# One attention chunk of the context in float16 parts, the context copy on ScalarE, and changes at both ends of the program

## The edit

From turn 3 to turn 14, chunk 4 of the context is computed from float16 parts: ScalarE writes the high part of the probabilities (`probs_high`), VectorE subtracts it to make the low part (`probs_low`), and TensorE takes three float16 passes with `hl`, the parts of x that already exist for the scores. The chunk runs last, in the order 5, 6, 7, 4. `hl` gets two places, and `norm_x` waits for the place of two batches ago. The copy of the context moves from VectorE to ScalarE (`ctx_out`), where it stands ahead of `inner_relus`; the square of x moves behind the second pair of exponentials. At the start, the first batch of the network's second pair is computed into the joined banks `ps_b` and `ps_c`, six filling matmuls (`keep_awake`) go, and the table entries of experts 2 and 3 are made before the loop. At the end, batch 12 is turned by the DMA as the ones before it, instead of by TensorE, and one gather of wide rows stands behind the transposing DMA `turned_y`.

```diff
 # TensorE
-            def hidden_expanded(u):
-                wait(pe, s_gelu, 2 * u)
+            def hidden_expanded(u, batches):
                 pe.wait_ge(s_expand, NG * (u + 1))
...
+                if u == 0:
+                    hidden_expanded(0, (0, 1))
+                    pe.wait_ge(s_gw_rows, 2)
+                    hidden_expanded(1, (0,))
                 if u == 1:
-                    project(1, 0)
+                    wait(pe, s_gelu, 1)
+                    hidden_expanded(1, (1,))
...
-                if u == 0:
-                    keep_awake(4, ps_c[:, :])
...
-                if u == 1:
-                    h_transposes(2, 0)
-                    keep_awake(2, ps_c[:, :])
...
+            LATE = (5, 6, 7, SPLIT_CHUNK)
...
+                    last = c == (SPLIT_CHUNK if chunks == LATE else NT - 1)
+                    if in_parts(i, c):
+                        context_in_parts(i, q, c, last)
+                        continue
                     wait(pe, s_exp, 8 * i + c + 1)
...
+            def context_in_parts(i, q, c, last):
+                wait(pe, s_p_lo, i - FIRST_SPLIT + 1)
+                for n, (x_part, p_part) in enumerate(((0, 0), (1, 0), (0, 1))):
+                    for f in range(2):
+                        m = pe.matmul(ps_o[f * D:(f + 1) * D, :], hl[:, q, c, x_part * D:(x_part + 1) * D],
+                                      probs_part[:, p_part, f * HALF:(f + 1) * HALF],
+                                      start=False, stop=(last and n == 2))
+                m.then_inc(s_pv, 1)
...
-                if isinstance(i, int) and i == B1:
-                    y_transposes(B - 4, ps_c)
 # ScalarE
-                    wait(act, s_pv, 8 * (i - 1) + c + 1)
+                    wait(act, s_pv, 8 * (i - 1) + (c + 1 if c < NT // 2 else NT))
...
+            def ctx_out(b):
+                wait(act, s_pv, 8 * (b + 1))
+                wait(act, s_ctxt, b)
+                act.activation(ctx_t[:, :], ps_o[:, :], ACT.Identity).then_inc(s_ctx, 1)
+
+            def probs_high(i):
+                wait(act, s_exp, 8 * i + SPLIT_CHUNK + 1)
+                act.activation(probs_part[:, 0, :], probs[:, SPLIT_CHUNK, :], ACT.Identity).then_inc(s_p_hi, 1)
...
                 if has(0) and not begun:
                     exps(i, q, 0)
-                if has(2) and not begun:
-                    square(n1, xsq, i + 2)
+                if has(-1):
+                    ctx_out(i - 1)
                 if has(-2):
                     inner_relus(i - 2)
                 if has(0):
                     exps(i, q, 1)
+                if has(2) and not begun:
+                    square(n1, xsq, i + 2)
...
                     exps(i, q, 2)
+                if has(0) and in_parts(i, SPLIT_CHUNK):
+                    probs_high(i)
 # VectorE
             experts_to_table(0)
+            experts_to_table(CHUNK)
...
-                    experts_to_table(CHUNK)
...
+            def probs_low(i):
+                wait(dve, s_p_hi, i - FIRST_SPLIT + 1)
+                dve.tensor_tensor(probs_part[:, 1, :], probs[:, SPLIT_CHUNK, :], probs_part[:, 0, :], ALU.subtract)\
+                   .then_inc(s_p_lo, 1)
...
                     norm_y(i - 1)
-                if has(-3) and not (isinstance(i, int) and i == B1):
+                if has(0) and in_parts(i, SPLIT_CHUNK):
+                    probs_low(i)
+                if has(-3):
                     split_y(i - 3)
...
-            result(B - 4, Q2, ps_c[:, :], batch(h_all, B - 4))
-            ctx_out(B1)
             attended(B1, Q1)
+            result_turned(B - 4, Q2)
 # SyncE (DMA queue), last two turns
+                if has(-1):
+                    turned_y(i - 1)
                 if isinstance(i, int) and i == B2:
                     select_wide(1, B2)
-                if has(-1):
-                    turned_y(i - 1)
...
+            turned_out(B - 4)
```

More of the change, by code:

```diff
@@ L22 @@
+import itertools
 import math
@@ L60 @@
 LAYER_SCALE = W_SCALE * H_SCALE
+SPLIT_CHUNK = 4
+FIRST_SPLIT = 3
 WI_SCALE = 64.0
@@ L96, in tower @@
         h3_end = at("h3_end", [P, T], F32, 24 * T)
+        probs_part = at("probs_part", [P, 2, T], F16, 28 * T)
         rows_x = at("rows_x", [P, EXPANDED, PARTS * 2, NG, P], F16, 8 * T)
@@ L170, in tower @@
         y_t_end = xsq
-        hl = sb("hl", [P, NT, 2 * D], F16)
+        hl = sb("hl", [P, 2, NT, 2 * D], F16)
         hi_lo = sb("hi_lo", [P, 2, T], F16)
@@ L197, in tower @@
         ps_a = ctx.enter_context(nc.psum_tensor("ps_a", [P, HALF], F32))
-        ps_b = ctx.enter_context(nc.psum_tensor("ps_b", [P, HALF], F32))
-        ps_c = ctx.enter_context(nc.psum_tensor("ps_c", [P, HALF], F32))
+        ps_bc = ctx.enter_context(nc.psum_tensor("ps_bc", [P, T], F32))
+        ps_b, ps_c = ps_bc[:, 0:HALF], ps_bc[:, HALF:T]
         hid = (ps_o, ps_a)
@@ L244, in tower @@
         s_pv = sem("s_pv")
+        s_p_hi = sem("s_p_hi")
+        s_p_lo = sem("s_p_lo")
         s_ctx = sem("s_ctx")
@@ L303, in tower, with hidden_place @@
         Q1, Q2, Q3 = B1 % 2, B2 % 2, B3 % 2
+        def hidden_place(b):
+            if b < 2 * EXPANDED:
+                return (ps_s[:, 0, :], ps_s[:, 1, :], ps_bc[:, :], ps_s[:, 0, :])[b]
+            return ps_s[:, b % 2, :]
         def rows(quad):
@@ L371, in by_parity, with in_parts @@
             return ap[:, :].rearrange("p (j f t) -> p f j t", f=2, t=P)
+        def in_parts(i, c):
+            return c == SPLIT_CHUNK and not (isinstance(i, int) and (i < FIRST_SPLIT or i == B1))
         def over_d(ap):
@@ L400, in turned @@
                 sp.dma_start_transpose(hi_lo[:, q, :].rearrange("p (k t) -> p k t", t=P),
-                                       hl[:, :, :].rearrange("p k d -> p (k d)")).then_inc(s_hilo[q], 16)
+                                       hl[:, q, :, :].rearrange("p k d -> p (k d)")).then_inc(s_hilo[q], 16)
             def swap(b, q):
@@ L535, in low_x @@
             def low_x(b, q):
-                low(n1, xn[:, q, :], hl[:, :, 0:D], hl[:, :, D:2 * D], b)
+                low(n1, xn[:, q, :], hl[:, q, :, 0:D], hl[:, q, :, D:2 * D], b)
             def low_y(b):
@@ L576, in _ @@
             pipeline(pool, turn, *MAIN_LOOP)
+            add_low(B - 4)
             wait(pool, n2["cen"], B)
@@ L650, in hidden_expanded @@
                 for t, (w_part, x_part, v) in enumerate(terms):
-                    for quad in range(QUADS):
-                        e, f = quad // 2, quad % 2
-                        m = pe.matmul(ps_s[:, e, f * HALF:(f + 1) * HALF], w_rows[rows(quad), w_part, v, :],
+                    for e, f in itertools.product(batches, range(2)):
+                        quad = 2 * e + f
+                        m = pe.matmul(hidden_place(2 * u + e)[:, f * HALF:(f + 1) * HALF], w_rows[rows(quad), w_part, v, :],
                                       rows_x[rows(quad), u, 2 * x_part + v, :, :].rearrange("p j f -> p (j f)"),
@@ L659, in mlp_step @@
             def mlp_step(u):
+                if u == 0:
+                    hidden_expanded(0, (0, 1))
+                    pe.wait_ge(s_gw_rows, 2)
+                    hidden_expanded(1, (0,))
                 if u == 1:
-                    project(1, 0)
+                    wait(pe, s_gelu, 1)
+                    hidden_expanded(1, (1,))
                 if u == EXPANDED:
-                    pe.wait_ge(s_gw_rows, 2)
                     pe.wait_ge(s_rows, 32)
                     pe.wait_ge(s_rows_pool, 32)
-                if u < EXPANDED:
-                    hidden_expanded(u)
-                elif u < STEPS:
+                if EXPANDED <= u < STEPS:
                     wait(pe, s_gelu, 2 * u)
@@ L677, in mlp_step @@
                         m.then_inc(s_hid, 1)
-                if u == 0:
-                    keep_awake(4, ps_c[:, :])
                 if u >= 2:
                     for e in range(2):
-                        if u > 2 or e == 1:
-                            h_transposes(u, e)
+                        h_transposes(u, e)
                 if u == STEPS:
@@ L689, in mlp_step @@
                     for e in range(2):
-                        if u > 1 or e == 1:
-                            project(u, e)
-                if u == 1:
-                    h_transposes(2, 0)
-                    keep_awake(2, ps_c[:, :])
+                        project(u, e)
             for u in range(STEPS + 1):
                 mlp_step(u)
+            LATE = (5, 6, 7, SPLIT_CHUNK)
             def context(i, q, chunks):
@@ L707, in context @@
                         m = pe.matmul(ps_o[f * D:(f + 1) * D, :], xn[:, q, c * D:(c + 1) * D],
-                                      probs[:, c, f * HALF:(f + 1) * HALF], start=(c == 0), stop=(c == NT - 1))
+                                      probs[:, c, f * HALF:(f + 1) * HALF], start=(c == 0), stop=last)
                     m.then_inc(s_pv, 1)
+            def context_in_parts(i, q, c, last):
[6 more added lines that the diff above has]
```

(28 more changed lines are left out.)

## The program it belongs to

```python
# B, T, D, H = 16, 1024, 64, 128; 16 experts, one expert per 256 tokens; all float32
def _mlp(feats, W1, b1, ln_g, ln_b, W2, b2):       # the network: feats of each byte, D wide
    h = layernorm(feats @ W1 + b1) * ln_g + ln_b   # 2D wide
    return gelu(h) @ W2 + b2
def _L0_attn_ref(inputs):
    scores = einsum('bnd,bmd->bnm', inputs, inputs) / sqrt(D)
    return einsum('bnm,bmd->bnd', softmax(scores), inputs)
def _L0_ffn_ref(x, ...):
    h = relu(x @ Wi.T + bi)
    for l in range(2):
        h = relu(h @ Ws[l].T + bs[l] + h @ Wr[l, e].T + br[l, e] + h)   # e: the expert of the token's route
    return h @ Wo.T + bo

h = _mlp(spectral_features(x), ...)
h = h + _L0_attn_ref(layernorm(h))
h = h + _L0_ffn_ref(layernorm(h), ...)
return h                                             # 16 x 1024 x 64
```

## The kernel as it stood

| | |
|---|---|
| time, median of 3 runs | 340.6 us (340.39 to 340.77) |
| profiled execution | 340.0 us, span 337.8 us |
| TensorE matmul busy | 329.6 us, 98% |
| VectorE busy | 266.3 us, 79% |
| ScalarE busy | 254.5 us, 75% |
| GpSimd busy | 155.2 us, 46% |
| ScalarE exponential, 128x1024 (L967) | 1,035 ns each, x128 |
| VectorE copy of the context, 128x512 (L1336) | 683 ns, in 168 to 185.7 us |
| VectorE float32 tensor_tensor, 128x512 (L1257) | 681 ns, in 168 to 185.7 us |

### Profiler output for the unedited kernel

One profiled execution on the slowest core, in us unless ns is written; L12 is line 12 of the kernel. 1 busy time (PEld: TensorE's weight loads), 2 busy tenths in 40 slices (PEclk: granted clock), 3 DMA queues, 4 the chain that ended last, 5 costly groups with the idle time before them and its releaser, 6 DMA issues.

```text
span 337.8 us, 7329 instructions
## 1 busy us (share of the span) xinstructions
PE 329.6 (98%) x2136; PEld 137.7 (41%) x2136; DVE 266.3 (79%) x471; ACT 254.5 (75%) x496; POOL 155.2 (46%) x163
## 2 busy tenths in 40 slices
PE   6999999999999999999999999999999999999995
PEld 2333432333444344444434344444343434343553
DVE  6989898776777888888888887978788887846553
ACT  1579876677877878787979788787878787777772
POOL 6303320364554556555664647273736374614210
PEclk9999999999999999999999999999999999999999
DMA  4600420235335436353535344445443444534403
GB/s 106 227 17 1 82 45 2 40 84 95 96 65 125 96 83 135 81 116 86 124 93 115 87 112 106 109 93 125 93 112 87 114 100 119 123 108 111 99 0 93
DMA packets 76490, 31.29 MB, mean 93 GB/s; under 512 B 65766, under 2 KB 74216, under 8 KB 76344
## 3 DMA queue, kind: packets, MB, share of 16 engines
q1 hardware_dynamic: 74420, 28.36, 36.2%
q0 software_dynamic: 320, 2.38, 2.0%
q10 hardware_dynamic: 1732, 0.33, 0.4%
HBM read 2.68 MB, written 4.46 MB: 21 GB/s over the span
## 4 chain that ended last, share of the span: by engine, by line
PE 89%; DVE 3%; issue 2%; ACT 2%; SPq 2%; DMA 1%; DVEq 0%; ACTq 0%
PE ps_o L707 32%; PE ps_s L623 25%; PE ps_a L735 3%; PE ps_c L770 3%; PE ps_c L715 3%; PE ps_c L587 2%; PE ps_a L753 2%; PE ps_a L756 2%; PE ps_b L756 2%; PE ps_b L753 2%; PE ps_b L754 2%; PE ps_a L754 2%; PE ps_o L632 2%; PE ps_a L632 1%; ACT probs L947 1%
## 5 line engine op out<-in xcount | busy, mean ns | idle before, releaser
L967 ACT ACTIVATE probs<-ps_s 128x1024 f32<-128x1024 f32 x128 | 130.4, 1035 | 10.8 <-PE ps_s L623 8.3
L707 PE MATMUL ps_o<-probs,xn 128*64 128x512 f32 x512 | 118.0, 599 | 0.0
L623 PE MATMUL ps_s<-lo_hi,hi_lo 64*128 64x512 f16 x256 | 76.7, 378 | 0.0
L623 PE MATMUL ps_s<-hi_lo,lo_hi 64*128 64x512 f16 x256 | 75.8, 378 | 0.0
L527 POOL TENSOR_TENSOR lnstat<-lnstat,minus_half 128x8 f32<-128x8 f32 x31 | 60.6, 1956 | 2.4
L707 PEld LDWEIGHTS ps_o<-probs,xn 128*64 128x64 f32 x512 | 33.5, 136 | 66.7 <-issue 59.5
L1289 DVE SCALAR_TENSOR_TENSOR h_lo<-h,h_hi 128x512 f16<-128x512 f32 x56 | 48.4, 864 | 5.8
L533 POOL TENSOR_TENSOR hl<-xn,hl 128x512 f16<-128x512 f32 x16 | 18.5, 1158 | 67.1 <-DVE hl L1265 67.1
L623 PE MATMUL ps_s<-hi_lo 64*128 64x512 f16 x128 | 48.1, 376 | 0.0
L623 PE MATMUL ps_s<-lo_hi 64*128 64x512 f16 x128 | 48.1, 376 | 0.0
L1284 DVE TENSOR_SCALAR h_hi<-h 128x512 f16<-128x512 f32 x56 | 29.9, 534 | 15.8 <-ACT h L990 15.8
(11 more groups left out here) (213 smaller groups left out, 592.6 us busy)
## 6 DMA issues: line engine op xcount, KB each, us to landing
wsel<-table SPq DMA_DIRECT2D x56, 129.0 KB, 2.0
lo_hi<-hi_lo SPq DMA_DIRECT2D x32, 128.0 KB, 2.3
out_h<-y_out SPq DMA_DIRECT2D x15, 256.0 KB, 2.6
stage<-in_experts POOLq DMA_DIRECT2D x1, 2064.0 KB, 7.8
wide<-stage SPq DMA_DIRECT2D x8, 129.0 KB, 2.0
hi_lo<-hl SPq DMA_TRANSPOSE x16, 3.1
yn_t<-hl SPq DMA_TRANSPOSE x15, 3.1
y_turned<-y_part SPq DMA_TRANSPOSE x12, 3.1
```

The costliest lines, as they stand in the source:

```text
L623: m = pe.matmul(ps_s[:, c % 2, f * HALF:(f + 1) * HALF], keys[f][:, c * P:(c + 1) * P], queries[f][:, f * HALF:(f + 1) * HALF], start=(n = ...
L707: m = pe.matmul(ps_o[f * D:(f + 1) * D, :], xn[:, q, c * D:(c + 1) * D], probs[:, c, f * HALF:(f + 1) * HALF], start=(c == 0), stop=(c == ...
L967: act.activation(probs[:, c, :], ps_s[:, c % 2, :], ACT.Exp, scale=float(D) ** -0.5, accum_out=denom[:, q, c:c + 1]).then_inc(s_exp, 1)
```

## Timing with the edit

The kernel now needs 0.58% more time.

The changed kernel takes 342.5 us (median of 12 runs, 341.57 to 343.45) against 340.44 us for the kernel before in the same runs (340.06 to 342.17). The ratio is 1.0058, with a 95% interval of 1.0041 to 1.0076: slower by about 2 us, where 4 us less had been forecast. The profiled execution after is one of 343.45 us, the slowest of the 12, with a span of 341.0 us; so the two traces differ by 3.2 us of span (337.8 before), more than the medians do.

What follows compares the result with a forecast made beforehand. TensorE was taken to bound the kernel in the turns; 2.4 us there, 0.8 at the start and 0.8 at the end sum to 4.0 us less, giving 336.6 us, range 334.4 to 339.2 us.

Steps and rivals of the forecast that it cites:

- The split chunk: In the turns: three float16 passes, 0.70 us, replace a float32 chunk of 0.895; saves about 0.20 us, 2.4 in 12 turns.
- The extra work on ScalarE and VectorE: In the turns: ScalarE at 16.0 us in 18 and VectorE at 15.7 both fit below TensorE's 17.6.
- The start: Third gelu, put at 19.92 us, can come some 2 us earlier; busy VectorE gives part back, leaving 0.8 us.
- The transposes that leave TensorE: At the end: transposes of 0.59 us leave TensorE, part of the 0.8 us forecast there.
- the one sentence on the queue: At the end: the transposing DMA is no longer held by the gather, which gives another 0.2 us.
- The way to a slower end that the forecast named: In 12 turns: late context copy holds back relus and exponentials, 0.5 us new wait each; 342.6 us; slower given 0.08.

## Review

### Why the prediction was wrong

It was wrong in its direction and its range: 336.6 us was forecast (334.4 to 339.2) as faster, and the kernel got slower, from 340.4 to 342.5 us. **The main cause is where the gathers of wide expert rows (four DMAs each, `wide<-stage`, for the last two batches) stand in the DMA queue: ahead of transfers that TensorE waits for in the last turns. The change put one of them behind the transposing DMA of y,** and there it holds the queue for 4.6 us ahead of the transfers on which GpSimd, and then TensorE, depend. That move alone, in the old kernel, cost 4.4 us (344.89 instead of 340.52 us). With both gathers moved behind those transfers and all else of the change kept, the kernel took 336.24 us. Of the 6.3 us between this and the changed kernel, 1.9 are the move itself, as the gather put back in its old place alone gave 340.56 us; the other 4.3 stay lost with the old order too.

- **The split chunk (one chunk of the context in three float16 passes), forecast at 0.20 us a turn and 2.4 us in all, held.** Most turns fell from 17.59 to 17.38 us, and the 12 turns together, from inner layer to inner layer, by 2.9 us without the 0.17 us of wait that also went; some of the turns before had taken 17.8 us.
- **The extra work on ScalarE and VectorE was forecast to fit into their waits, and it did in the turns.** In 168 to 186 us ScalarE went from 14.25 to 16.17 us of work, and TensorE stayed busy for 18.00 of 18.00 us. The copy of the context took 0.60 us, the high part of the probabilities 1.12 and the low part 1.22, near the 0.7, 1.04 and 1.4 us of the forecast. VectorE's load fell to 14.48 us where 15.7 had been forecast from 15.01: its four `h_lo` instructions of a turn took 0.69 us each instead of 1.11, which the sum did not have and no run took apart.
- **The start, forecast at 0.8 us, gave 0.79 us:** the first inner layer began at 72.63 instead of 73.42 us. That it agrees so well is partly luck: the forecast took the fourth gelu, at 19.92 us, for the third, which stood at 18.91, and let it come 2 us earlier, where it came 1.55.
- **The transposes that leave TensorE, 0.59 us, left it.** The stretch between the last two inner layers fell by 0.41 us, from 16.66 us to 16.25 without the new wait. Together with the rest TensorE was ready for the last inner layer at 313.25 us instead of 317.5, 4.3 us ahead (0.79 at the start, 2.9 and 0.17 in the turns, 0.41 here); the sum had been 4.0.
- **The step that failed is the one sentence on the queue: that the transposing DMA, no longer held by the gather, would bring another 0.2 us.** It priced what the gather stops holding, not what it holds from now on. What it priced did come: the old kernel waits 0.17 us for that DMA, and the wait went. But in the old order about half of the gather filled a stretch in which the transposing DMA had to wait for its data anyway. In the new order the queue first stands idle for 2.3 us, and then the gather's four DMAs delay the selection of expert weights and the output DMA of batch 11 behind them. That output DMA went out at 305.54 us, 1.1 us later than before, and GpSimd adds its result before it makes the low part of batch 14's y. TensorE came 4.3 us earlier than before and waited 4.7 us, where it had not waited at all.
- **The price of a wait was more than the wait.** After it TensorE ran at the lower clock, 1.2 GHz, from about 318 to 324 us, and the way from the last inner layer to the end took 23.1 us instead of 20.3. The forecast had no term for this. So 4.3 us less, 4.7 us of wait and 2.8 us of low clock make the 3.2 us by which the span grew.
- **The way to a slower end that the forecast named was another one:** ScalarE and VectorE handing over late, by 0.5 us of new wait in each of 12 turns, which gave 342.6 us. That this is so near the 342.5 us measured is chance. The context copy does wait 1.2 us for the split chunk, but TensorE has no wait from it: it was busy for 18.00 of 18.00 us, and the turns got shorter. One late handover did come from VectorE, but to GpSimd: beside VectorE's new subtraction, GpSimd's own took 2.07 us instead of 1.2. With VectorE's placed later the last wait fell from 4.7 to 2.9 us and the kernel took 341.57 us, 0.9 us less, so this is the smaller part.

Putting only the gather back in its old place gave 340.56 us, no gain over the old kernel. There it holds back the transposing DMA for batch 13, which goes out at 297.60 us as in the old kernel (297.66), and TensorE, which now comes earlier, waits 2.9 us for it. The old order cost only 0.17 us before because TensorE came later. In two of the ten runs with the gather put back the mean granted clock was 0.997 or more, and they took 338.6 and 338.8 us.

What is left open: the order that keeps the gain has 0.1 us to spare ahead of the last inner layer, and whether more can be gained there was not tried. What a wait costs through the clock was read from single traces and from a few runs with a higher mean clock, and not isolated by a run of its own.

### What to carry to other kernels

When a change shortens the bounding engine's work, every transfer and helper that used to be early is due earlier too; list what the last turns wait for, and check that each has more slack than the time to be gained. On a queue that takes its transfers in the order of the program, as the DMA queue did in every trace here, moving a transfer behind one that has to wait for its data can leave the queue idle meanwhile (here 2.3 us), and all that follows comes later: price the move by the whole queue up to the next wait that counts, with its idle stretches. A wait of the matrix engine near the end may have to be paid twice, once as idle time (here 4.7 us) and once at the lower clock (2.8 us more).

### What the hardware showed that was not expected

GpSimd's subtraction of 128x512 takes 1.15 us with VectorE idle beside it (at 312.26 us of the kernel before) and 2.07 us when VectorE's subtraction of 128x1024, 1.22 us long, begins 0.2 us ahead of it. In the timeline of the changed kernel VectorE's begins at 290.86 us and ends at 292.08; GpSimd's begins at 291.03 and ends 1.02 us after VectorE's, nearly its whole length without VectorE:

```profile
290.86 1.22 DVE L1380 TENSOR_TENSOR probs_part<-probs,probs_part 128x1024 f16<-128x1024 f32 x1
```

```profile
291.03 2.07 POOL L550 TENSOR_TENSOR hl<-yn,hl 128x512 f16<-128x512 f32 x1 [1.34 <-DVE hl L1316]
```

The Trainium skill, page "SBUF — State Buffer", section "SBUF: two separate sides", says that VectorE instructions with two SBUF inputs and GpSimd instructions that read SBUF share a pair of ports as an exclusive lock for the whole instruction, not as a split of bandwidth. The trace agrees to within 0.13 us: 1.02 us are left after VectorE's end, where GpSimd's alone takes 1.15. With VectorE's subtraction placed later GpSimd's fell back to a mean of 1.22 us.

The gather's four DMAs of 129 KB keep the queue for 4.59 us, about 1.1 us each, though each lands a median 2.0 us after its issue and the next one goes out before that. So the queue is held by the issue of the DMAs, 0.49 to 0.54 us each, with a read of the expert's number ahead of each, and not until they land. The Trainium skill, page "Perfetto Trace Analysis", section "What "DMA-bound" means", says that slices on the issuing engine's track are the making of descriptors and not the moving of data; the trace agrees, with slices of 0.49 to 0.54 us on the queue beside the 2.0 us to landing.

After an idle stretch of 4.7 us TensorE's granted clock was 0.50 for some 6 us of full work, and one matmul piece of a layer took 0.21 us instead of 0.11. With an idle stretch of 2.9 us a turn earlier, in the kernel with the gather back in its old place, the mean clock of 300 to 306 us was 0.72. With no such wait, in the kernel with both gathers moved, it stayed at 1.00 there.

The chain of waits of the changed kernel gives TensorE 28% and the DMA queue 22% of the span, although TensorE was busy with no gap over 0.1 us from 42 us to 313 us. It follows the last wait back into the loop of GpSimd and the queue, which ran in step with TensorE, with as little as 0.12 us to spare in a turn. A chain like this says which loop has no slack left; it doesn't say that this loop set the pace of the turns.
